# A graph attention layer with a mixture of experts on one core: every third chunk of edges takes no pair of node blocks through the experts

## The chip, the core and the metric

The kernel runs on one core of one Trainium2 chip. The metric is the device time of one execution in microseconds (us), as the median of several runs; less is better. The engines are TensorE (PE in the profile, PEld for its weight loads), VectorE (DVE), ScalarE (ACT), GpSimd (POOL) and SyncE (SP). A "q" behind an engine's name is its sequencer, which handles branches and registers.

## The reference

There are 3750 nodes of 256 features and 60000 edges, sorted by target node. The first part is a graph attention layer with 8 edge types and 4 heads, the second a mixture of 8 experts with the best two weighed in:

```python
feat_all = jnp.einsum('ni,rhid->rnhd', layernorm(x), conv_weights)
feat_src_e = feat_all[edge_type, edge_src]
el = jnp.sum(feat_src_e * attn_l[edge_type], axis=-1)
er = jnp.sum(feat_all[edge_type, edge_dst] * attn_r[edge_type], axis=-1)
e = jax.nn.leaky_relu(el + er, negative_slope=0.2)
ex = jnp.exp(e - jax.ops.segment_max(e, edge_dst)[edge_dst])
alpha = ex / jax.ops.segment_sum(ex, edge_dst)[edge_dst]
x = x + jax.ops.segment_sum(alpha[..., None] * feat_src_e, edge_dst) + h_bias
t = layernorm(x)                       # tokens of the second part
rw, re = top_k(softmax(t @ router_w.T), 2)       # rw then sums to one
out = t
for e in range(8):
    out = out + combine[:, e:e+1] * (gelu(t @ w1[e] + b1[e]) @ w2[e] + b2[e])
x = x + out
```

## The kernel before

The first stage, up to about 340 us, computes the features of all nodes for all 8 edge types and stores them in memory. The change lies in the second stage.

The edges are laid out in 528 slots of up to 128 edges, sorted by target. The nodes are 30 blocks ("windows") of 128, and each slot belongs to one window. Low windows have few edges and high windows many, so early chunks move through two or more windows and late ones through less than one. 24 slots make a chunk, and there are 22 chunks. I call them chunk 0 to chunk 21. For each chunk:

- GpSimd gathers the source rows of its 24 slots (L943), one indirect DMA a slot, into one of three buffers, `G_first`, `G_second` and `G_third`. It refills half a buffer once TensorE has used those slots (the wait for `s_use` at L936).
- VectorE and ScalarE compute the attention weights of the chunk ahead: `logits`, `row_maxima`, `carries` and `shifted` on VectorE, `rescale` and `weights` on ScalarE. They are steps of the chunk before, interleaved with its matmuls, and TensorE takes part with small transposes (`steps`, L1056, called at L1141). The first, `turn_logits` (L1032), comes after 3 of the 12 slot pairs, so all of the next chunk's gathers must have landed by then.
- The gathered rows are weighed in place, four slots at a time: the first 16 by VectorE (`weigh`, L1364) and the last 8 by ScalarE (L1236). VectorE also makes the 0/1 matrices `OH` of targets (`places`, L1354).
- TensorE sums the weighed rows by target node (L1136) into a PSUM bank that is opened (L1020) and closed (L1024) for each "cell", the part of a window that lies in the chunk. ScalarE copies the finished cell out (L1171) and VectorE merges the first one of a chunk with the chunk before (L1497 to L1505).

After each chunk each of the three engines calls `pairs` (L912): if the windows done so far hold a pair of windows not yet handled, one such pair goes through `window`. It takes the pair through router and norm and the pair before it through the 8 experts: matmuls L1065 (up) and L1079 (down), gelu L1204, and the weighed sum L1385. There are 15 pairs. I call them pair 0 to pair 14. At most one is taken a chunk; those left at the end run in `last_pairs` (L919), followed by a closing `window(NV)` for the last pair's experts.

The chunks are a loop of 7 turns with 3 chunk bodies each, one for each buffer (`DEPTH` is 3, and `b` is 0, 1 or 2). Chunk 21 is a fourth body behind the loop, with `b` equal to 0. The branch at L915 jumps over the pair's code when there is none to take; the branch at L1149 (L1258 on ScalarE) closes the loop. All three engines keep their own copy of the counter `done` and of the decision, and the condition at L915 is a comparison of registers.

Of the kernel before, what the change touches and what calls it, by code (L numbers as in the profile page):

```python
# [51 lines left out]
def gnn_moe(nc, x, edges, dst, conv_w, attn_l, attn_r, h_bias, router_w, w1, b1, w2, b2, out):  # L52
# [14 lines left out]
    DEPTH = 3  # L67
# [23 lines left out]
    with ExitStack() as ctx:  # L91
# [719 lines left out]
        with ExitStack() as c4:  # L811
# [100 lines left out]
            def pairs(eng, done, hi, body):  # L912

                lo = eng.snap(done, min_val=0, max_val=NV - 1)
                with eng.If(lo < (hi >> 1)):  # L915
                    body(nc.s_assert_within(lo, 0, NV - 1, skip_runtime_bounds_check_because="a pair of windows"))
                    eng.reg_add(done, done, 1)
# [5 lines left out]
            with nc.Block() as block:  # L923
# [77 lines left out]
                def _(eng):  # L1001
                    eng.wait_ge(s_z, 5)
                    cell = eng.alloc_register("open_cell")
                    done = eng.alloc_register("windows_done")
# [4 lines left out]
                    def load_cells(c):  # L1009
                        eng.reg_mov(packed, eng.value_load(chunk_cells[0:1, bass.ds(c, 1)], min_val=0,  # L1010
                                                           max_val=2 ** (CP2 + 5) - 1))

                    def bank_of(at):
                        return psh[:, bass.ds((at & 1) * 512, ROW)]

                    def open_cell():
                        at = eng.snap(cell, min_val=0, max_val=NW + NC)

                        eng.wait_ge(s_bank, at + 1)
                        eng.matmul(bank_of(at), zero16[0:1, 0:P], zero16[0:1, :], start=True, stop=False)  # L1020

                    def close_cell():
                        at = eng.snap(cell, min_val=0, max_val=NW + NC)
                        eng.matmul(bank_of(at), zero16[0:1, 0:P], zero16[0:1, :], start=False, stop=True)\  # L1024
                           .then_inc(s_win, 1)
                        eng.reg_add(cell, cell, 1)
# [90 lines left out]
                    def chunk(c, b, last=False):  # L1117
                        now = eng.snap(packed, min_val=0, max_val=2 ** (CP2 + 5) - 1)
                        fresh = now >> 5

                        open_cell()
                        for q in range(CP2):
                            if q > 0:
                                with eng.If((fresh >> q) & 1):
                                    close_cell()
                                    open_cell()
                            at = eng.snap(cell, min_val=0, max_val=NW + NC)
                            if q % 2 == 0:
                                eng.wait_ge(s_wt, c * (CP2 // 2) + q // 2 + 1)
                                if q // 2 < WV:  # L1130
                                    eng.wait_ge(s_g, c * WV + q // 2 + 1)
                                else:
                                    eng.wait_ge(s_ga, c * (C // 4 - WV) + q // 2 - WV + 1)
                            for u in range(2):
                                j = 2 * q + u
                                eng.matmul(bank_of(at), OH[:, j, :], G[b][:, j, :], start=False, stop=False)\  # L1136
                                   .then_inc(s_use, 1)
                            if q == 9 and not last:
                                load_cells(c + 1)
                            if q % 3 == 2 and not last:  # L1140
                                steps[q // 3](c + 1)  # L1141
                        close_cell()
                        pairs(eng, done, now & 31, lambda v: window(v, v))

                    load_cells(0)
                    for st in steps:
# [2 lines left out]
                    with eng.Fori(0, TURNS) as i:  # L1149
                        for b in range(DEPTH):  # L1150
                            chunk(i * DEPTH + b, b)
# [5 lines left out]
                def _(eng):  # L1157
# [4 lines left out]
                    done = eng.alloc_register("windows_done")  # L1162
# [59 lines left out]
                    def chunk(c, b, last=False):  # L1222
                        now = eng.value_load(chunk_cells[0:1, bass.ds(c, 1)], min_val=0, max_val=2 ** (CP2 + 5) - 1)
                        fresh = now >> 5
                        eng.reg_add(win_of, win_of, fresh & 1)


                        eng.reg_mov(to, STAGE)
                        eng.wait_ge(s_mg, c * 3 + 3)
                        if not last:  # L1230
                            breaks(c + 1)

                        eng.wait_ge(s_x3, c + 1)
                        for j in range(4 * WV, C):
                            for h in range(H):
                                ws = eng.activation(G[b][:, j, h * HD:(h + 1) * HD], G[b][:, j, h * HD:(h + 1) * HD],  # L1236
                                                    ACT.Copy, scale=G[b][:, j, D + h:D + h + 1])
                            if j % 4 == 3:
                                ws.then_inc(s_ga, 1)
                        for q in range(CP2):  # L1240
                            if q > 0:
                                with eng.If((fresh >> q) & 1):
                                    copy_cell()
                                    eng.reg_add(win_of, win_of, 1)
                                    eng.reg_add(to, win_of, 2)
                            if last:
                                continue
                            if q == 8:
                                rescale(c + 1)
                            if q == 11:  # L1250
                                weights(c + 1, (b + 1) % DEPTH)
                        copy_cell()
                        pairs(eng, done, now & 31, lambda v: window(v, v))

                    breaks(0)
                    rescale(0)
# [9 lines left out]
                def _(eng):  # L1266
# [11 lines left out]
                    done = eng.alloc_register("windows_done")  # L1278
# [193 lines left out]
                    def chunk(c, b, i, last=False):  # L1472
                        ahead = c + 1, (b + 1) % DEPTH, i + (b + 1) // DEPTH
                        if not last:
                            logits(*ahead)
                        places(c, 2)
                        weigh(c, b, 3)
                        places(c, 3)
                        if not last:
                            row_maxima(*ahead)  # L1480
                        places(c, 4)
                        places(c, 5)
                        info = eng.value_load(chunk_info[0:1, bass.ds(c, 1)], min_val=0, max_val=2 ** 15 - 1)
                        if not last:
                            carries(*ahead)
                            shifted(*ahead)
                        if not last:
                            for q in range(2):
                                places(c + 1, q)
                            weigh(c + 1, (b + 1) % DEPTH, 0)  # L1490

                        first = nc.s_assert_within(info & 31, 0, NW - 1,
                                                   skip_runtime_bounds_check_because="a window")
                        acc = hacc[:, bass.ds(first + 2, 1), :]

                        eng.wait_ge(s_bank, ((info >> 5) & 31) + (info >> 10) + 3)
                        eng.tensor_tensor(acc[:, :, 0:D].rearrange("p a (h d) -> p (a h) d", h=H),  # L1497
                                          acc[:, :, 0:D].rearrange("p a (h d) -> p (a h) d", h=H),
                                          resc[:, b, :].unsqueeze(2).to_broadcast([P, H, HD]),
                                          ALU.mult).then_inc(s_mg, 1)  # L1500
                        eng.tensor_tensor(acc[:, :, D:ROW].rearrange("p a h -> p (a h)"),
                                          acc[:, :, D:ROW].rearrange("p a h -> p (a h)"), resc[:, b, :],
                                          ALU.mult).then_inc(s_mg, 1)
                        eng.wait_ge(s_mg, c * 3 + 5)
                        eng.tensor_tensor(acc, acc, hacc[:, STAGE:STAGE + 1, :], ALU.add).then_inc(s_mg, 1)  # L1505
                        eng.wait_ge(s_mg, c * 3 + 6)
                        if not last:
                            for q in range(1, 3):
                                weigh(c + 1, (b + 1) % DEPTH, q)
                        pairs(eng, done, info & 31, lambda v: window(v, v))  # L1510

                    for q in range(2):
                        places(0, q)
# [58 lines left out]
```

## Time and profile before

| | |
|---|---|
| median of 3 runs | 1260.26 us (1259.1 to 1262.24) |
| profiled execution, its own time | 1256.92 us |
| profiled execution, span of the core | 1254.8 us |
| mean granted TensorE clock | 0.941 |
| busy: TensorE, VectorE, GpSimd, ScalarE | 1077.5, 791.2, 587.3, 504.5 us |

The span runs from the first to the last instruction. The rows further down are of the profiled execution. A bracket such as [1.24 <-issue] behind a row says how long the engine stood idle before it, and what ended that; "issue" means that nothing which the profile shows was waited for. The granted clock is 1.00 at 2.4 GHz and 0.50 at 1.2 GHz.

### The profile page before, as it was taken

What the parts mean: (1) busy time and instruction counts of PE and PEld (TensorE: products, weight loads), DVE (VectorE), ACT (ScalarE), POOL (GpSimd) and SP (SyncE); (2) the same over time, 40 slices, a digit from 0 to 9 for tenths busy, and PEclk for the clock granted to TensorE, in tenths of its full rate; (3) what the DMA queues carried; (4) which work ended last, traced back from release to release, by engine and by line L of the source; (5) the groups of instructions that cost most, each with busy time, mean ns of one, the idle gap of its engine ahead of it and who ended that gap; (6) DMA issues with size and microseconds to landing.
All of it is one profiled execution on the core that took longest, in us unless ns stands there. A gap on an engine that the chain in (4) does not pass through costs nothing.

```text
span 1254.8 us, 21403 instructions
## 1 busy us (share of the span) xinstructions
PE 1077.5 (86%) x4886; PEld 782.5 (62%) x4887; DVE 791.2 (63%) x2156; ACT 504.5 (40%) x1491; POOL 587.3 (47%) x613
## 2 busy tenths in 40 slices
PE   5798999993055999999999998997899799696898
PEld 2355455551033877877877877875678576484687
DVE  7826499994344676576676675676566667565552
ACT  3455322221033344345345345345443536335342
POOL 1113000003677776654564564564866577775000
PEclk9899999997567999999999999999899899898899
DMA  7565767664653334322332232332333333337000
GB/s 249 166 171 183 198 233 241 254 256 133 167 177 100 107 97 112 90 82 75 86 86 75 81 94 75 82 90 75 96 108 90 84 96 104 100 96 88 3 2 14
DMA packets 74394, 147.96 MB, mean 118 GB/s; under 512 B 23257, under 2 KB 47999, under 8 KB 70895
## 3 DMA queue, kind: packets, MB, share of 16 engines
q0 software_dynamic: 25664, 71.30, 22.2%
q1 hardware_dynamic: 34127, 42.60, 10.7%
q10 hardware_dynamic: 14432, 31.95, 7.5%
q8 instruction: 85, 1.39, 0.5%
q14 instruction: 86, 0.70, 0.2%
HBM read 105.77 MB, written 40.05 MB: 116 GB/s over the span
## 4 chain that ended last, share of the span: by engine, by line
PE 54%; POOL 8%; issue 7%; DVE 2%; ACT 1%; DMA 1%; ACTq 0%; DVEq 0%; POOLq 0%
PE ph L1065 17%; PE py L1079 16%; PE psh L1136 15%; POOL G_third L943 4%; POOL G_second L943 2%; POOL G_first L943 2%; PE psW L1097 1%; ACT G_first L1236 1%; PE psW L1113 1%; PE psh L1024 1%; DMA G_first<-node_rows,ir 1%; PE psW L1106 0%; DVE xo L1385 0%; PE psh L1020 0%; PE psS L1045 0%
## 5 line engine op out<-in xcount | busy, mean ns | idle before, releaser
L1079 PE MATMUL py<-w2s,hT 128*128 128x256 f32 x1024 | 243.0, 380 | 0.0
L1065 PE MATMUL ph<-hacc,w1s 128*128 (+1 forms) x1024 | 242.6, 382 | 0.1
L506 PE MATMUL psf<-wsb,xnT 128*128 128x512 f32 x480 | 234.5, 616 | 0.0
L1385 DVE SCALAR_TENSOR_TENSOR xo<-py,comb,xo 128x256 f32 (+1 forms) x256 | 112.6, 480 | 184.2 <-PE py L1079 182.7
L1079 PEld LDWEIGHTS py<-w2s,hT 128*128 128x128 f32 x1024 | 193.4, 190 | 25.7
L1065 PEld LDWEIGHTS ph<-hacc,w1s 128*128 128x128 f32 x1024 | 189.6, 190 | 30.9 <-issue 5.7
L1204 ACT ACTIVATE hT<-ph,b1s 128x256 f32<-128x256 f32 x256 | 107.0, 468 | 237.6 <-PE ph L1065 237.6
L943 POOL DMA_INDIRECT G_third<-node_rows,ir x168 | 178.9, 1065 | 50.2 <-issue 49.0
L943 POOL DMA_INDIRECT G_second<-node_rows,ir x168 | 176.5, 1051 | 50.5 <-issue 48.5
L943 POOL DMA_INDIRECT G_first<-node_rows,ir x168 | 172.8, 1028 | 50.0 <-issue 48.1
L451 ACT COPY fsb<-psf 128x512 f32<-128x512 f32 x120 | 70.4, 586 | 153.0 <-PE psf L506 146.6
L506 PEld LDWEIGHTS psf<-wsb,xnT 128*128 128x128 f32 x480 | 84.4, 194 | 65.9 <-issue 65.4
L1136 PE MATMUL psh<-G_first,OH 128*128 128x260 f32 x384 | 107.6, 431 | 8.0 <-issue 6.5
L370 POOL DMA_INDIRECT G_first<-node_rows,ir x24 | 22.7, 947 | 181.0 <-DMA node_rows<-fsb 174.0
L1136 PE MATMUL psh<-G_third,OH 128*128 128x260 f32 x336 | 89.6, 412 | 11.5 <-issue 8.2
L1136 PEld LDWEIGHTS psh<-G_first,OH 128*128 128x128 f32 x384 | 77.5, 213 | 30.1 <-issue 17.4
L1136 PE MATMUL psh<-G_second,OH 128*128 128x260 f32 x336 | 87.2, 404 | 5.6 <-issue 4.8
L1354 DVE TENSOR_TENSOR OH<-iota_f,dloc 128x512 f32<-128x512 f32 x132 | 86.1, 679 | 0.0
L1136 PEld LDWEIGHTS psh<-G_third,OH 128*128 128x128 f32 x336 | 62.5, 199 | 28.8 <-issue 19.0
L1136 PEld LDWEIGHTS psh<-G_second,OH 128*128 128x128 f32 x336 | 61.4, 195 | 22.2 <-issue 13.4
L940 POOL TENSOR_TENSOR ir<-el_idx,zero_i 128x12 int32<-128x12 int32 x42 | 11.1, 264 | 130.8 <-PE psh L1136 130.3
L1032 PE MATMUL psS<-ident,elog 128*96 128x128 f32 x22 | 7.3, 330 | 71.3 <-DVE elog L1298 70.3
(255 smaller groups left out, 1330.8 us busy)
## 6 DMA issues: line engine op xcount, KB each, us to landing
node_rows<-fsb ACTq DMA_DIRECT2D x24, 1040.0 KB, 4.8
dlb<-slot_targets SPq DMA_DIRECT2D x33, 512.0 KB, 4.1
node_rows<-fsb ACTq DMA_DIRECT2D x5, 1024.0 KB, 6.5
residual_rows<-xt SPq DMA_DIRECT2D x5, 768.0 KB, 4.6
xin<-residual_rows SPq DMA_DIRECT2D x15, 256.0 KB, 2.8
out_dram<-xo SPq DMA_DIRECT2D x14, 256.0 KB
xt<-in_x_dram SPq DMA_DIRECT2D x4, 768.0 KB, 5.1
G_first<-node_rows,ir POOLq DMA_INDIRECT x192
```

Of the source, the lines that this page charges most:

```text
L370: eng.indirect_dma_start(G_first[:, j, :], None, feat_rows, bass.IndirectOffsetOnAxis(ap=ir2[:, j // HALF, j % HALF:j % HALF + 1], axis=0) ...
L451: eng.copy(fsb[:, b, 2 * c:2 * c + 2, 0:D], feature_bank(t, c)[:, :].rearrange("p (r d) -> p r d", r=2)).then_inc(s_fa, 1)
L506: mm = eng.matmul(feature_bank(t, c)[:, :], xnT[:, t % TR, k, :], wsb[:, k, 2 * c:2 * c + 2, :].rearrange("p r d -> p (r d)"), start=(k == ...
L943: eng.indirect_dma_start(G[q // 2][:, q % 2 * HALF + j, :], None, feat_rows, bass.IndirectOffsetOnAxis(ap=ir2[:, q, j:j + 1], axis=0))\
L1024: eng.matmul(bank_of(at), zero16[0:1, 0:P], zero16[0:1, :], start=False, stop=True)\
L1065: mm = eng.matmul(ph[e % 2][:, hh * J * P:(hh + 1) * J * P] .rearrange("p (j n) -> p j n", j=J), w1s[:, k, e, hh * P:(hh + 1) * P], hacc[: ...
L1079: mm = eng.matmul(py[e % 2][:, j * D:(j + 1) * D], hT[:, e % 2, hh, j, :], w2s[:, hh, e, :], start=(hh == 0), stop=(hh == KD - 1))
L1097: mm = eng.matmul(psB[:, j, :], cT[:, j, :], b2s[:, :], start=True, stop=True)
L1136: eng.matmul(bank_of(at), OH[:, j, :], G[b][:, j, :], start=False, stop=False)\
L1204: eng.activation(hT[:, e % 2, hh, :, :].rearrange("p j n -> p (j n)"), ph[e % 2][:, hh * J * P:(hh + 1) * J * P], ACT.Gelu, bias=b1s[:, e, ...
L1354: eng.tensor_tensor(OH[:, 4 * q:4 * q + 4, :], iota_f[:, :].unsqueeze(1).to_broadcast([P, 4, P]), dloc[:, bass.ds(c * C + 4 * q, 4)].unsqu ...
L1385: eng.scalar_tensor_tensor(acc, py[e % 2][:, j * D:(j + 1) * D], comb[:, bass.ds(r * J + j, 1), e], acc, ALU.mult, ALU.add).then_inc(s_ya, 1)
```

## The change

The call of `pairs` behind a chunk is now made only where `b` is not `DEPTH - 1`, on TensorE, ScalarE and VectorE alike. `b` is known when the program is built, so the third chunk body of the loop has neither the comparison nor the pair's code. The chunks concerned are 2, 5, 8, 11, 14, 17 and 20.

```diff
@@ TensorE, chunk
                         close_cell()
-                        pairs(eng, done, now & 31, lambda v: window(v, v))
+                        if b != DEPTH - 1:
+                            pairs(eng, done, now & 31, lambda v: window(v, v))
@@ ScalarE, chunk
                         copy_cell()
-                        pairs(eng, done, now & 31, lambda v: window(v, v))
+                        if b != DEPTH - 1:
+                            pairs(eng, done, now & 31, lambda v: window(v, v))
@@ VectorE, chunk
                             for q in range(1, 3):
                                 weigh(c + 1, (b + 1) % DEPTH, q)
-                        pairs(eng, done, info & 31, lambda v: window(v, v))
+                        if b != DEPTH - 1:
+                            pairs(eng, done, info & 31, lambda v: window(v, v))
```

On TensorE, the end of the loop's third chunk body before: the last slot's matmul and the last transpose, the close of the cell (L1024), then the comparison and the branch over the pair's code, which begins at L1062.

```order
L1136 MATMUL psh<-G_third,OH 128x260 x2
L1054 MATMUL psS<-ident,wrow 128x96
L1024 REGISTER_ALU
L1024 ISA
L1024 MATMUL psh<-zero 128x260
L1026 ISA
L915 REGISTER_ALU x2
L915 COMPARE_AND_BRANCH
L1062 ISA
L1065 ISA
L1065 MATMUL ph<-hacc,w1s 128x256
```

And the end of the pair's code in that body before, where the loop closes and the first chunk body begins again:

```order
L1079 MATMUL py<-w2s,hT 128x256 x3
L917 REGISTER_ALU
L915 UNCONDITIONAL_BRANCH
L1149 REGISTER_ALU
L1149 COMPARE_AND_BRANCH
L1118 ISA
L1020 REGISTER_ALU
L1020 ISA
L1020 MATMUL psh<-zero 128x260
```

The same place of the changed kernel (the loop's line is now L1150):

```order
L1136 MATMUL psh<-G_third,OH 128x260 x2
L1054 MATMUL psS<-ident,wrow 128x96
L1024 REGISTER_ALU
L1024 ISA
L1024 MATMUL psh<-zero 128x260
L1026 ISA
L1150 COMPARE_AND_BRANCH
L1118 ISA
L1020 REGISTER_ALU
L1020 ISA
L1020 MATMUL psh<-zero 128x260
```

The 64 rows from the comparison to the end of the pair's code are gone, and the loop's branch stands directly behind the close of the cell.

On ScalarE, the end of the same chunk body before: the last cell is copied out (L1171), then come the comparison and the pair's code, which begins with a table load.

```order
L1190 COPY G_first<-psS 128x4x24
L1168 ISA
L1171 REGISTER_ALU
L1171 ISA
L1171 COPY hacc<-psh 128x260
L1173 ISA
L915 REGISTER_ALU x2
L915 COMPARE_AND_BRANCH
L1195 ACT_TABLE_LOAD
```

And of the changed kernel, where each line number is one or two higher:

```order
L1191 COPY G_first<-psS 128x4x24
L1169 ISA
L1172 REGISTER_ALU
L1172 ISA
L1172 COPY hacc<-psh 128x260
L1174 ISA
L1260 COMPARE_AND_BRANCH
L1224 TENSOR_LOAD chunk_cells
```

Here too the loop's branch now follows the copy of the last cell at once.

## Rows read from the trace of the kernel before

**Rows 1.** The page's first line.

```profile
span 1254.8 us, 21403 instructions
```

**Rows 2.** Busy time by stretches: length, each engine, granted clock, DMA share, GB/s.

```profile
534.40:580.30 45.90, 44.63 (x209) 36.01 (x208) 30.07 (x97) 21.23 (x63) 25.17 (x26) 1.00 0.30 82
...
1043.30:1057.50 14.20, 13.18 (x59) 9.44 (x59) 11.29 (x39) 8.92 (x37) 8.99 (x10) 1.00 0.43 124
...
1130.50:1145.50 15.00, 13.66 (x62) 9.75 (x61) 11.54 (x39) 9.29 (x38) 11.81 (x12) 1.00 0.73 101
...
440.90:1191.10 750.20, 682.92 (x3097) 543.45 (x3096) 479.49 (x1496) 340.67 (x1076) 453.96 (x458) 0.96 0.34 86
```

**Rows 3.** Groups of TensorE's instructions from 440.9 to 1191.1 us.

```profile
L1065 PE MATMUL ph<-hacc,w1s 128*128 x832 | 197.2, 382 | 0.1
...
L1136 PE MATMUL psh<-G_third,OH 128*128 128x260 f32 x336 | 89.6, 412 | 11.5 <-issue 8.2 <-DVE G_third L1364 2.8
...
L1020 PE MATMUL psh<-zero 1*128 1x260 bf16 x43 | 12.4, 289 | 34.2 <-issue 32.4 <-ACT hacc L1171 1.1
```

**Rows 4.** Groups of GpSimd's instructions from 440.9 to 1191.1 us.

```profile
L943 POOL DMA_INDIRECT G_third<-node_rows,ir x144 | 154.2, 1071 | 43.2 <-issue 42.0 <-PE psh L1136 0.9 <-POOL ir L940 0.3
...
L940 POOL TENSOR_TENSOR ir<-el_idx,zero_i 128x12 int32<-128x12 int32 x35 | 9.3, 265 | 130.7 <-PE psh L1136 130.3
```

**Rows 5.** Single branches of TensorE's sequencer: ns min/median/max, start us.

```profile
L1149 PEldq COMPARE_BRANCH  x1: 3329/3329/3329, 761.8 to 761.8; - x1
...
L915 PEldq COMPARE_BRANCH  x1: 4362/4362/4362, 871.5 to 871.5; - x1
...
L1149 PEldq COMPARE_BRANCH  x1: 4779/4779/4779, 876.0 to 876.0; - x1
...
L915 PEldq COMPARE_BRANCH  x1: 361/361/361, 1056.8 to 1056.8; - x1
...
L1149 PEldq COMPARE_BRANCH  x1: 4928/4928/4928, 1077.6 to 1077.6; - x1
```

**Rows 6.** TensorE in order of time: start us, length us, [idle before].

```profile
626.92 0.28 PE L1020 MATMUL psh<-zero 1*128 1x260 bf16 x1 [1.00 <-issue]
...
881.20 0.39 PE L1020 MATMUL psh<-zero 1*128 1x260 bf16 x1 [8.99 <-issue]
881.73 5.03 PE L1136 MATMUL psh<-G_first,OH 128*128 128x260 f32 x12
...
995.85 0.39 PE L1020 MATMUL psh<-zero 1*128 1x260 bf16 x1 [8.44 <-issue]
...
1082.93 0.39 PE L1020 MATMUL psh<-zero 1*128 1x260 bf16 x1 [8.53 <-issue]
...
1130.75 2.90 PE L1136 MATMUL psh<-G_second,OH 128*128 128x260 f32 x12
...
1147.10 2.02 PE L1136 MATMUL psh<-G_third,OH 128*128 128x260 f32 x8 [1.37 <-DVE G_third L1364]
1152.40 2.10 PE L1136 MATMUL psh<-G_third,OH 128*128 128x260 f32 x4 [3.29 <-issue]
1160.15 0.45 PE L1032 MATMUL psS<-ident,elog 128*96 128x128 f32 x1 [5.65 <-DVE elog L1298]
1160.91 5.38 PE L1136 MATMUL psh<-G_third,OH 128*128 128x260 f32 x12 [0.31 <-issue]
...
1176.99 0.39 PE L1020 MATMUL psh<-zero 1*128 1x260 bf16 x1 [3.38 <-issue]
1177.48 13.51 PE L1136 MATMUL psh<-G_first,OH 128*128 128x260 f32 x48
```

**Rows 7.** VectorE in order of time, in chunk 20.

```profile
1159.48 0.26 DVE L1295 TENSOR_TENSOR eraw<-G_first,er_all 128x96 f32<-128x96 f32 x1 [9.33 <-DMA G_first<-node_rows,ir]
```

**Rows 8.** Busy time by stretches as in rows 2, short ones behind two loop ends.

```profile
881.20:886.20 5.00, 4.86 (x12) 3.68 (x13) 0.00 (x0) 4.01 (x17) 3.95 (x5) 0.51 0.42 108
...
625.00:630.00 5.00, 3.54 (x16) 2.04 (x14) 3.85 (x15) 1.34 (x7) 0.00 (x0) 1.00 0.24 67
```

## The prediction

> **What bounds the kernel now.** I read the page's head first, for the span of 1254.8 us [rows 1]. The change touches only the second half, the loop over 22 chunks, so I then read the busy time by stretches. I number the chunks 0 to 21 and the pairs 0 to 14; chunk 2 opens at 440.9 us, and up to there both kernels run the same chunks with the same pair. From there to the last slot matmul of chunk 21, at 1191.1, it is 750.2 us, and TensorE is busy in 682.9 of them [rows 2]. A chunk followed by a pair takes 45.9 us and TensorE works in 44.6 of them; a chunk alone takes 14.2 or 15.0 us [rows 2]. A pair is thus 45.9 - 15 = 30.9 us. All 13 pairs of the stretch (832 records of the up projection, 64 a pair) are TensorE's time [rows 3].
>
> Beside it GpSimd gathers: one row gather costs (154.2 + 43.2) / 144 = 1.37 us with its idle time, 24 of them 33 us. It stood still for 130.3 us, waiting for TensorE to free a buffer [rows 4]. So TensorE bounds the paired chunks (45.9 against 33) and the gathers bound a run of chunks without a pair (15 against 33). Before, pairs are taken as early as allowed, so the end of the loop has hardly any: chunk 18 has the last, and 19, 20 and 21 have none. There chunk 20 stands still, because it must turn the logits of chunk 21, whose last gather lands 9.33 us late for VectorE [rows 7].
>
> The third thing to see is the stall behind unpaired chunks. TensorE's rows in order of time show 8.99 us of nothing between chunks 11 and 12 [rows 6]. Its sequencer spends them in two branches: 4.36 us to jump over the pair's code, then 4.78 us to jump back to the loop's start. The same loop branch behind the pair of chunk 8 takes 3.33 us, mostly under the matmuls still queued, and a jump over the pair code at the middle chunk 0.36 us [rows 5].
>
> **The change part by part.** The third copy of the chunk body (chunks 2, 5, 8, 11, 14, 17, 20) loses its pair code and its comparison. Before, pairs 0 to 13 follow chunks 1 to 10, 12, 13, 15 and 18; each is taken as soon as its windows are done, so no pair can go earlier. With every third chunk barred they follow chunks 1, 3, 4, 6, 7, 9, 10, 12, 13, 15, 16, 18, 19 and 21. Each lands no earlier than before, so the windows are ready. Chunk 21 is in the copy behind the loop and takes pair 13; pair 14 and the closing pass stay behind all chunks in both. No work is saved: both kernels run 20 chunks and 13 pairs after 440.9 us. The comparison is one of idle time and clock.
>
> Removed:
> 1. Idle at chunk openings: 32.4 us in the stretch under "issue" [rows 3]. It holds 8.99, 8.44 and 8.53 at chunks 12, 15, 18, 3.38 at chunk 21 [rows 6], and the rest of about 3 behind the pairs of chunks 2, 5 and 8.
> 2. Waits in chunks 17 and 20: 2.8 us for weighed rows [rows 3], and in chunk 20 3.29 and 5.65 us of gather delay [rows 6]. Together 11.8 us. A later pair stands before or between these chunks, so the gathers have caught up.
> 3. The slow clock behind these stalls. Twelve slot matmuls take 2.90 us at full clock; behind the stall of chunk 12 they take 5.03, so 2.1 are lost, and I put the same on chunks 15 and 18. Chunk 20 loses 5.38 - 2.90 and about 1 on the four that took 2.10. Chunk 21's 48 take 13.51 against 4 x 2.90, 1.9 lost [rows 6]. With 1 for chunk 17 that is 12.7 us.
> The three make 56.9 us. As a check: 13 x 30.9 + 19 x 14.8 + 11.6 = 694.5, and 750.2 less this is 55.7.
>
> Added:
> 4. Six bare loop ends (behind chunks 2, 5, 8, 11, 14, 17). No matmuls of a pair cover the branch, so its whole length becomes idle time: at chunk 11 two branches of 9.14 us gave a gap of 8.99. The length lies between the 3.33 behind a pair and the 4.93 behind a jump, the least and the most of the six that went back [rows 5]; I take 4.3, nearer to the upper end because gathers are under way at every bare loop end, as they were behind the jumps: 6 x 4.3 = 25.8 us, and 20 to 30 by the bounds.
> 5. The clock at these six. At the loop end behind a pair, with 1.00 us idle [rows 6], the granted clock stayed at 1.00; after 8.99 us it was 0.51 (the 1.2 GHz level) for the next 5 us [rows 8]. A gap of 4.3 is between. The nearest row is 3.38 us before chunk 21, and its matmuls ran slow [rows 6]. So I charge 2.2 us each, 13.2 us; the bounds are nothing and 5.
> 6. Chunk 21 now follows chunk 20 with no gap, so it waits for its first weighed rows as chunk 20 does (1.37 us [rows 6]), and for ScalarE's, which are weighed one after another: 3 us. Chunk 3 opens 28 us earlier and may wait 1 us for chunk 4's gathers. Together 4, between 1 and 7.
> The missing comparison on VectorE and ScalarE I put at nothing: ScalarE reloads its own loop under TensorE's gap, and in 45.9 us ScalarE is busy for 21.2 and VectorE for 30.1 [rows 2]. The jump over the pair at chunk 0 stays; its copy lies at the same place.
>
> Item 5 is where the Trainium skill speaks against this change. "TensorE: Matmul & The Clock Gate", section "Why this matters for your kernels", says in my words that one idle gap between bursts of matmuls, if long enough, brings the low clock back. By that rule all six loop ends pay; by the rows of the short gaps alone none would, and the sum would differ by those 13.2 us.
>
> Sum: 56.9 - 25.8 - 13.2 - 4.0 = 13.9 us gained. The profiled execution took 1256.9 us for a span of 1254.8, so it would become 1243.0 and 1240.9. The median before is 1260.3, 3.3 above the profiled one; on the median the forecast is 1246.4, which I give as 1246.
>
> **The rivals.**
> - A, the forecast: spread pairs, six uncovered branches, clock falls each time: 1246. With branches of 3.3 or 4.9 us and clock losses of 1.5 or 3 us it is 1236 to 1256.
> - B, the clock stays up at the six loop ends. For it: no fall at 1.00 us. Against it: slow matmuls behind 3.38. Without item 5: 1260.3 - 27.1 = 1233.
> - C, the gathers take over. A cycle of three chunks lasts 2 x 45.9 + 15 + 4.3 + 2.2 = 113 us on TensorE and 3 x 33 = 99 us on GpSimd, so 14 us are in hand in each; against it stand the 130.3 us of waiting [rows 4]. If one wait like chunk 20's 9 us stays: 1255.
> - D, slower. Mechanism: the bare loop end costs more than a short gap. With a branch of 4.9 us and the clock at half for the whole of a stretch as long as chunk 12's, 5 us lost, six make 59.4; 56.9 - 59.4 - 4 = -6.5, so 1267. It decides from 8.8 us a loop end, (56.9 - 4) / 6. For it: 8.99 us was seen, though for two branches. Against it: one branch is half of that.
> - E, the branch back becomes cheap, since the loop's code is shorter by a third, like the 0.36 us of one jump [rows 5]. Then items 4 and 5 go: about 1209. Against it: the six loop branches that went back took 3.33 to 4.93 us. "Runtime: NRT & Kernel Launch", section "Instruction fetch mechanics", has the rule in whose terms this is a question: a branch to a page not held waits for a fetch. The trace agrees as far as it has both kinds, 4.36 and 0.36 us.
> - F, the change moves nothing because the same number of pairs is left behind the loop (one in both). That is true of the count, but not of item 2 and the stalls: it would need new idle time equal to the old, which is D at its point of decision.
>
> **How the numbers follow.** A 0.60, B 0.20, C 0.06, D with F 0.09, E 0.05. The predicted time is A's. The range 1229 to 1257 holds A, B with a cheaper branch, and C; what it leaves out is E and D, some 0.14. A measurement of this kernel can tell about 0.3% from no change, here 3.8 us. Faster: A but for a sliver, B, E and half of C, 0.86; within 0.3%: 0.07; slower: 0.07.
>
> **What would show it.** Step 1: the opening of chunks 12, 15 and 18 idles for 3.3 to 4.9 us rather than 8.5 to 9, and chunk 3, 6 and 9 idle for as long rather than 1. Step 2: no wait for the logits of chunk 21 and no gather delay in chunk 20; GpSimd waits for TensorE up to the end. Step 5: granted clock near 0.5 behind each loop end. Chunk 21 ends near 1145 us and its pair near 1177. I am wrong if a loop end costs over 8.8 us, if GpSimd's waits vanish, or if a chunk between two pairs takes longer than 15 us. The weakest number is the clock's 2.2 us, then the length of a bare loop branch.

## The result, and the profile after

The change makes the kernel faster: 1226.45 us (4 runs, 1222.59 to 1227.13) against 1260.24 us before, a ratio of 0.9724 with a 95% interval of 0.970 to 0.9748. A second series gave 0.9701 (0.9676 to 0.9726). The forecast was 1246 us and its range began at 1229: the direction was right, the gain of 34 us is more than twice the 14 forecast, and the time lies outside the range.

The page of the changed kernel begins:

```profile
span 1225.3 us, 21333 instructions
```

The schedule is the one forecast. Busy time by stretches (length, then PE, PEld, DVE, ACT, POOL, granted clock, DMA share, GB/s): chunk 2 alone, chunk 3 behind the first bare loop end, chunk 10 with its pair, chunk 8 alone, chunk 9 behind a loop end, chunk 12 behind one, chunk 21, and the whole stretch from the opening of chunk 2 to the end of pair 13.

```profile
442.20:457.40 15.20, 14.02 (x64) 9.88 (x63) 11.43 (x39) 9.46 (x39) 11.98 (x13) 1.00 0.36 99
457.40:481.50 24.10, 18.27 (x63) 11.91 (x61) 14.21 (x37) 10.21 (x41) 19.46 (x19) 0.79 0.35 92
...
733.40:778.60 45.20, 44.06 (x207) 35.87 (x206) 30.31 (x97) 20.94 (x62) 33.08 (x34) 1.00 0.41 109
670.70:685.20 14.50, 13.37 (x62) 9.66 (x61) 11.38 (x39) 9.11 (x38) 5.25 (x6) 1.00 0.26 73
685.20:702.70 17.50, 13.97 (x61) 9.40 (x59) 13.91 (x37) 9.72 (x40) 13.67 (x14) 1.00 0.34 93
...
793.70:811.40 17.70, 13.92 (x61) 9.40 (x59) 13.85 (x37) 9.67 (x40) 14.17 (x14) 1.00 0.34 92
1116.60:1131.20 14.60, 12.96 (x51) 10.23 (x49) 7.97 (x11) 8.45 (x34) 0.00 (x0) 0.88 0.01 3
442.20:1162.10 719.90, 679.69 (x3099) 539.12 (x3099) 478.10 (x1491) 341.43 (x1078) 456.54 (x458) 0.99 0.34 88
```

The same 20 chunks and 13 pairs that took 750.2 us [rows 2] take 719.9. TensorE's busy time differs by 3.2 us alone, so the rest of the gain in this stretch, 27 us, is idle time that is gone. A chunk with a pair still takes 45.2 us. Chunks 9 and 12, each behind a bare loop end, take 17.5 and 17.7 us, about 3 more than chunks 8 and 11 ahead of them (14.5 and 15.1), and not the 6.5 that steps 4 and 5 charged. Chunk 3 is longer, 24.1 us where it took 15.7 before, and so is chunk 6, 20.8 us at a granted clock of 0.84.

Where the idle time of TensorE went is in the groups of its instructions over this stretch (busy and mean, then idle before and who ended it):

```profile
L1065 PE MATMUL ph<-hacc,w1s 128*128 x834 | 197.8, 382 | 0.0
L1136 PE MATMUL psh<-G_first,OH 128*128 128x260 f32 x336 | 92.3, 423 | 17.9 <-DVE G_first L1366 10.8 <-issue 5.8 <-DVE OH L1356 0.6
...
L1020 PE MATMUL psh<-zero 1*128 1x260 bf16 x43 | 11.9, 278 | 2.1 <-ACT hacc L1172 1.3
...
L1045 PE MATMUL psS<-downe,onesr 1*128 1x4 f32 x38 | 7.3, 260 | 2.0 <-ACT downe L1185 1.9
L1032 PE MATMUL psS<-ident,elog 128*96 128x128 f32 x19 | 6.0, 316 | 6.2 <-DVE elog L1300 5.5
```

The 32.4 us under "issue" at the openings of cells [rows 3] are gone but for less than 1 us. In their place stand 10.8 us at seven chunks, waiting for VectorE to weigh the first rows, and smaller waits for ScalarE (1.3 and 1.9) and for the next chunk's logits (5.5, of which 3.16 in chunk 3). That last wait is not in every execution: a second profile of the same kernel (that of the second series, experiment 8) lacks it, and has 1.8 us in all for the logits.

GpSimd's wait for a buffer fell from 130.3 us [rows 4] to 44.5. Its last gather is issued at 1067.9 us in place of 1151.4: with a chunk without a pair in every three, buffers come free sooner, and it no longer stands behind a long run of pairs:

```profile
L940 POOL TENSOR_TENSOR ir<-el_idx,zero_i 128x12 int32<-128x12 int32 x35 | 8.2, 233 | 45.0 <-PE psh L1136 44.5
```

One bare loop end, that between chunks 8 and 9, on TensorE in order of time:

```profile
685.05 0.28 PE L1024 MATMUL psh<-zero 1*128 1x260 bf16 x1
685.17 0.27 PE L1020 MATMUL psh<-zero 1*128 1x260 bf16 x1
687.01 3.28 PE L1136 MATMUL psh<-G_first,OH 128*128 128x260 f32 x12 [1.56 <-DVE G_first L1366]
690.62 0.31 PE L1032 MATMUL psS<-ident,elog 128*96 128x128 f32 x1 [0.34 <-DVE elog L1300]
```

The next chunk opens with no gap. Its sequencer's branch, and the branch over the pair's code at chunk 0, which the change left as it was:

```profile
L1150 PEldq COMPARE_BRANCH  x1: 207/207/207, 684.3 to 684.3; - x1
...
L915 PEldq COMPARE_BRANCH  x1: 4290/4290/4290, 380.2 to 380.2; - x1
```

The loop branch takes 0.21 us where it took 3.33 to 4.93 [rows 5]. That was rival E, to which I gave one chance in twenty. But E's time, 1209, is wrong too: the time came out near B's 1233. So two things had to be explained: why the branch is cheap, and why the time is not lower still.

### The profile page after: what moved, and what is told of

Read it like the earlier page. It is cut to its first block, busy times and chain, and to the rows that moved or that the text cites. A ratio compares the mean times of both kernels' runs of the same rounds, so it can differ in the third digit from the quotient of the medians.

```text
span 1225.3 us, 21333 instructions
## 1 busy us (share of the span) xinstructions
PE 1074.6 (88%) x4886; PEld 778.4 (64%) x4887; DVE 791.2 (65%) x2156; ACT 503.9 (41%) x1491; POOL 590.1 (48%) x613
## 4 chain that ended last, share of the span: by engine, by line
PE 56%; issue 5%; POOL 5%; ACT 3%; DVE 2%; ACTq 1%; DMA 0%; DVEq 0%; POOLq 0%
PE ph L1065 19%; PE py L1079 18%; PE psh L1136 14%; POOL G_second L943 3%; ACT G_first L1237 2%; POOL G_third L943 2%; PE psW L1097 1%; PE psW L1113 1%; PE psh L1024 1%; PE psW L1106 1%; PE psS L1045 1%; DVE xo L1387 1%; PE psS L1032 0%; DVE elog L1300 0%; PE psh L1020 0%
## 5 line engine op out<-in xcount | busy, mean ns | idle before, releaser
L943 POOL DMA_INDIRECT G_third<-node_rows,ir x168 | 189.3, 1127 | 50.5 <-issue 49.7
L943 POOL DMA_INDIRECT G_second<-node_rows,ir x168 | 173.0, 1030 | 49.5 <-issue 47.9
L943 POOL DMA_INDIRECT G_first<-node_rows,ir x168 | 169.7, 1010 | 49.1 <-issue 46.3
L1136 PE MATMUL psh<-G_first,OH 128*128 128x260 f32 x384 | 107.6, 429 | 19.1 <-DVE G_first L1366 10.8
L370 POOL DMA_INDIRECT G_first<-node_rows,ir x24 | 22.8, 951 | 181.0 <-DMA node_rows<-fsb 174.0
L1136 PE MATMUL psh<-G_third,OH 128*128 128x260 f32 x336 | 84.7, 395 | 5.5 <-issue 5.1
L1136 PEld LDWEIGHTS psh<-G_third,OH 128*128 128x128 f32 x336 | 59.6, 189 | 21.4 <-issue 12.3
L1237 ACT ACTIVATE G_first<-G_first 128x64 f32<-128x64 f32 x256 | 61.9, 332 | 1.7 <-DVE hacc L1507 1.7
```

Source lines behind the costliest of these rows:

```text
L370: eng.indirect_dma_start(G_first[:, j, :], None, feat_rows, bass.IndirectOffsetOnAxis(ap=ir2[:, j // HALF, j % HALF:j % HALF + 1], axis=0) ...
L943: eng.indirect_dma_start(G[q // 2][:, q % 2 * HALF + j, :], None, feat_rows, bass.IndirectOffsetOnAxis(ap=ir2[:, q, j:j + 1], axis=0))\
```

## The experiments

**1. Is the branch cheap because the loop is short?** Counted in the built programs, with four instructions for a matmul on 4-byte data and two for a transpose or a 2-byte one, as the trace records them, TensorE's loop had 1963 instructions before and has 1634 now. This kernel adds 82 matmuls to each of the two pair copies, which never run.

```diff
+                        def padded(v):
+                            window(v, v)
+                            if not last:
+                                with eng.If((v >> 5) & 1):      # v is below 15
+                                    for _ in range(82):
+                                        eng.matmul(psW[:, 0:ROW], zero16[0:1, 0:P], zero16[0:1, :],
+                                                   start=True, stop=True)
+
                         if b != DEPTH - 1:
-                            pairs(eng, done, now & 31, lambda v: window(v, v))
+                            pairs(eng, done, now & 31, padded)
```

> The changed kernel with TensorE's loop body made as long again as before the change (1970 instructions against 1634; before 1963), by 82 small matmuls behind the pair's code in the first and second chunk body, under a condition that is never true. Schedule and work are those of the changed kernel. Theory R (the loop's code now stays in TensorE's instruction memory, so the loop branch needs no fetch): the loop branch is back at 3.3 to 4.9 us from 0.2, the six bare loop ends idle for about 4 us, the clock falls behind them, and the time goes from 1226 to 1240 to 1250, which is where the forecast stood. Theory S (the branch is cheap because of where it stands, directly behind a chunk, and the length of the loop plays no part): loop branch 0.2 us and 1226 to 1228 us.

Measured: 1230.72 us (ratio to before 0.9783, 0.9756 to 0.981). The loop branch and the opening of chunk 9 in this kernel:

```profile
L1159 PEldq COMPARE_BRANCH  x1: 3693/3693/3693, 683.0 to 683.0; - x1
```

```profile
687.20 0.28 PE L1020 MATMUL psh<-zero 1*128 1x260 bf16 x1 [3.10 <-issue]
687.64 2.49 PE L1136 MATMUL psh<-G_first,OH 128*128 128x260 f32 x8 [0.17 <-DVE G_first L1375]
690.55 2.06 PE L1136 MATMUL psh<-G_first,OH 128*128 128x260 f32 x4 [0.42 <-issue]
```

The slow branch is back, so theory R holds for the cause. The time missed R's 1240 to 1250 by far: the fetch is worth 4 us by the medians, 7 by the ratios, and 6.4 where both kernels ran on one chip (experiment 8). The padding brings one branch of its own behind each pair, of 0.23 to 0.45 us. The groups of the same 20 chunks and 13 pairs show the sizes:

```profile
L1136 PE MATMUL psh<-G_first,OH 128*128 128x260 f32 x336 | 93.2, 429 | 7.4 <-issue 5.0 <-DVE G_first L1375 2.1
...
L1020 PE MATMUL psh<-zero 1*128 1x260 bf16 x43 | 11.8, 275 | 18.9 <-issue 18.2
...
L1045 PE MATMUL psS<-downe,onesr 1*128 1x4 f32 x38 | 7.2, 258 | 0.0
L1032 PE MATMUL psS<-ident,elog 128*96 128x128 f32 x19 | 5.6, 297 | 2.0 <-DVE elog L1309 1.3
```

Six loop ends idle for 18.2 us, 3.0 a piece. The wait for the weighed rows fell from 10.8 to 2.1, because VectorE weighs them while the code is fetched. The wait for the logits fell from 5.5 to 1.3, and that for ScalarE's `downe` from 1.9 to nothing. So the fetch costs 18 us and hides nearly 15 in these two executions, 4.2 of it the logits, most of which the second profile of the changed kernel does not wait for. In the 5 us behind the opening of chunks 9 and 12 the clock was 0.68 and 0.66 of full; the slot matmuls (2.49 for eight where 2.02 is normal, 2.06 for four where 1.14 is) lost 1.4 us at chunk 9. From its opening chunk 9 lasts 16.0 us; before it took 15.8, of which 0.85 was a wait for ScalarE that is absent here, so by the lengths it lost about 1 us. I put the loss at 1 to 1.4 us each:

```profile
687.20:692.20 5.00, 4.41 (x13) 2.96 (x14) 4.33 (x7) 4.01 (x18) 4.08 (x4) 0.68 0.30 81
798.10:803.10 5.00, 4.82 (x15) 3.77 (x16) 4.07 (x7) 3.79 (x17) 4.09 (x4) 0.66 0.27 71
```

How often code was fetched shows in the page's line of the instruction queue, in packets and MB, before and after:

```profile
q8 instruction: 85, 1.39, 0.5%
```

```profile
q8 instruction: 24, 0.39, 0.1%
```

The padded kernel has 85 again, and as TensorE's code alone differs there, this is TensorE's queue. The loop is gone back over six times, so the 61 packets are about ten for each return. "Runtime: NRT & Kernel Launch" of the Trainium skill, section "Instruction fetch mechanics", gives TensorE an instruction memory of 2048 instructions that is filled in blocks of 256, and says that a branch to code that is not held waits for a fetch. The trace agrees on the blocks and the wait: 1.39 MB in 85 packets is 16 KB each, and the branch that takes 3.69 us comes with the packets. On how much is held the measurement decides. The 1963 instructions are fewer than 2048 and are fetched again each turn; on the other side, the section lets a taken branch go without a fetch only within two such blocks, and the loop of 1634, over six blocks long, returns in 0.21 us.

**2. How short must it be?** The same with 25 matmuls in place of 82, 1742 instructions.

> The padded kernel with 25 small matmuls in each pair's code in place of 82: TensorE's loop has 1742 instructions, against 1634 of the changed kernel and 1970 of the padded one. It touches 8 blocks of 256 instructions; the changed kernel touches 7 and the padded one 9. If 8 blocks are held, the loop branch takes 0.2 us and the time is that of the changed kernel, 1226; if the block fetched ahead pushes the first one out, it takes 3.3 to 4.9 us, and the time is 1230 to 1231.

Measured: 1228.34 us (0.9756, 0.9729 to 0.9784). The page of this profile has 58 packets, and the loop branch takes 3.5 to 3.9 us at all six returns (the 76 ns are its last execution, which does not go back):

```profile
L1159 PEldq COMPARE_BRANCH  x7: 76/3730/3908, 456.2 to 1118.1; - x7
```

A loop of 1742 instructions is fetched again, by the packets nearly six blocks a return, and the changed kernel's of 1634 is not. Whether the border is one of touched blocks, 7 held and 8 not, is not shown: it rests on my count of where blocks begin, and the same kind of count failed for half of the jumps in experiment 7. No run has the padding's added branch in a loop of 1634 either; that the length brings the fetch back, and not this branch, rests on the kernel before, which has no such branch and fetches at 1963. The time is 2 us under the expected 1230 to 1231.

**3. Is it the spread of the pairs at all?** The kernel before with the new schedule alone: the third body keeps its code and its comparison, which never holds. The same edit stands on all three engines.

```diff
-                        pairs(eng, done, now & 31, lambda v: window(v, v))
+                        pairs(eng, done, now & (1 if b == DEPTH - 1 else 31), lambda v: window(v, v))
```

> The kernel before with the new schedule alone: the third chunk body keeps the pair's code and the comparison, but the comparison never lets a pair through. If the gain came from spreading the pairs, this is as fast as the changed kernel, 1226 us. If it came from the code that is gone, each of the six loop ends now has a jump over the pair's code and a loop branch, 8.5 to 9 us idle and about 2 us of slow clock, six times where it was three: 1260 - 57 + 6 x 11 + 4 = 1270 to 1276 us, slower than before.

Measured: 1262.93 us (1.0047, 1.0014 to 1.0079). Not as slow as the estimate, but 0.5% slower than before: with the jump in place, spreading the pairs gains nothing. The waits for gathers at the end are traded for stalls at six loop ends, 55.4 us where the kernel before had 32.4 under "issue" [rows 3]:

```profile
L1020 PE MATMUL psh<-zero 1*128 1x260 bf16 x43 | 12.6, 293 | 56.0 <-issue 55.4
```

The opening of chunk 9 in this kernel shows one of them. Twelve matmuls then take 4.66 us where 2.90 are normal [rows 6], so the clock costs 1.8:

```profile
696.42 0.39 PE L1020 MATMUL psh<-zero 1*128 1x260 bf16 x1 [8.37 <-issue]
696.92 4.66 PE L1136 MATMUL psh<-G_first,OH 128*128 128x260 f32 x12
```

From here to the padded kernel, which lacks the jump and still fetches at the loop branch, it is 32 us. TensorE's idle time at cell openings alone falls by 37, from 55.4 to 18.2. So of the 36 us between this kernel and the changed one, 32 come with the pair's code gone from the loop end, and the cheap loop branch is the smaller part. The comparison and the jump went on ScalarE and VectorE as well, and no run takes TensorE's alone.

**4. What is left at a loop end: ScalarE's own loop branch?** ScalarE's loop written out in full.

```diff
                     weights(0, 0)
-                    with eng.Fori(0, TURNS) as i:
+                    for i in range(TURNS):
```

> The changed kernel with ScalarE's loop written out in full, so that ScalarE has no loop branch. What is left at the loop ends of the changed kernel is 1.6 us until VectorE has weighed the first rows and, later in the chunk, idle time of 1 to 2 us. Theory A (ScalarE's 3.3 to 4 us at its own loop end delay its 32 scalings and so TensorE's last 8 slots and cell copies): that idle time goes, 1.5 to 2.5 us at six places, 1226 becomes 1212 to 1218. Theory V (VectorE's chain of merge, weighing and logits is what TensorE waits for): nothing moves, 1225 to 1228.

Measured: 1218.2 us (0.968, 0.9654 to 0.9705), at the upper end of theory A. The changed kernel's ScalarE at the loop end between chunks 8 and 9 stands still for 3.31 us before the copies that open its chunk, so its scalings end at 697.4 and it copies the cell only then:

```profile
685.56 0.38 ACT L1172 COPY hacc<-psh  x1
689.24 0.30 ACT L1179 CAST bkc<-brkt 96x129 f32 x1 [3.31 <-issue]
689.45 0.26 ACT L1181 CAST flc<-flag 1x96 f32 x1
689.62 7.74 ACT L1237 ACTIVATE G_first<-G_first 128x64 f32<-128x64 f32 x32
697.27 0.38 ACT L1172 COPY hacc<-psh  x1
```

Written out, ScalarE waits 1.72 us for VectorE's merge at such a place, and nothing is left under "issue"; the page's other instruction queue, q14, moves 66 packets in place of 79. The rows are of the loop end between chunks 14 and 15:

```profile
892.94 0.38 ACT L1172 COPY hacc<-psh  x1
895.03 0.30 ACT L1179 CAST bkc<-brkt 96x129 f32<-96x129 bf16 x1 [1.72 <-DVE hacc L1507]
```

So ScalarE's loop mattered too, and its stall was a fetch of code. VectorE's chunks are written out in both kernels, and it has no such stall.

**5. Another body without pairs.** The first in place of the third, on all three engines: `if b != 0:` for `if b != DEPTH - 1:`.

> The changed kernel with the first chunk body barred in place of the third. TensorE's loop has the same length, so it stays in memory under theory R, and pairs follow chunks 1, 2, 4, 5 and so on up to 20; chunk 21 has none. Loop ends now lie behind a pair, so ScalarE's loop branch is hidden; the jump over the pair at chunk 0 (3.8 us) is gone. Left at each unpaired chunk are the 1.6 us for the first weighed rows. Expected 1212 to 1220 us. If the loop ends cost nothing in the changed kernel beyond VectorE's chain: 1222 to 1226, the jump at chunk 0 alone.

Measured: 1231.8 us (0.9786, 0.9767 to 0.9806). A miss: slower than the changed kernel. I had taken a loop end behind a pair as covered. It is not on ScalarE, shown here at the end of chunk 11's pair and the start of chunk 12:

```profile
825.65 0.29 ACT L1220 ACTIVATE second<-second,zrow 128x2 f32<-128x2 f32 x1 [1.00 <-DVE second L1454]
829.72 0.30 ACT L1179 CAST bkc<-brkt 96x129 f32 x1 [3.77 <-issue]
...
837.77 0.38 ACT L1172 COPY hacc<-psh  x1
838.04 0.29 ACT L1185 ACTIVATE downe<-down_m,zrow 1x4 f32<-1x4 f32 x1
```

ScalarE finishes the pair at 825.9, TensorE at 826.7, and TensorE runs into the late ScalarE in the middle of the chunk, behind which the clock falls as well (eight matmuls in 3.16 us):

```profile
838.47 0.35 PE L1045 MATMUL psS<-downe,onesr 1*128 1x4 f32 x2 [1.36 <-ACT downe L1185]
...
841.02 3.16 PE L1136 MATMUL psh<-G_first,OH 128*128 128x260 f32 x8 [0.26 <-issue]
```

Now two chunks in three pay: the one behind the loop end for ScalarE, the one behind an unpaired chunk for VectorE's weighed rows. TensorE waits 8.9 us in all for VectorE's rows in `G_second` and 6.3 for ScalarE's `downe`. In the changed kernel both fall on the same chunk and overlap.

The loop branch of this kernel shows one thing more:

```profile
L1150 PEldq COMPARE_BRANCH  x7: 76/216/4737, 485.9 to 1152.8; - x7
```

The loop has 1634 instructions here too, and five of the six returns take 0.21 to 0.23 us, but the one behind chunk 8 takes 4.74, and the page has 32 packets in place of 24. The kernel of experiment 6, of the same length, has one such return, of 4.62 us behind chunk 11, and 32 packets as well. So a length of 1634 does not by itself keep every return cheap; what makes one slow stays open. It is not what set this kernel back: TensorE stood idle for 2.3 us at that opening, and the kernel of experiment 6 has such a stop as well and is 13 us faster.

**6. That version with ScalarE written out.** The edits of 4 and 5 together.

> The first chunk body barred in place of the third, and ScalarE's loop written out in full. With ScalarE's loop branch in place, barring the first body gave 1231.8 us: the loop end behind a pair was not covered, since ScalarE ends a pair 1 us before TensorE, fetches for 3.8 us, then scales for 7.7 us, and TensorE waited 1.4 us for a step that stands behind that and lost clock, about 2.5 us at each of six loop ends. Without the loop branch that goes: 1214 to 1219 us. If the waits had another cause than ScalarE's fetch, 1228 to 1232.

Measured: 1218.65 us (0.9678, 0.9651 to 0.9705), 13 us less than in experiment 5, as expected if ScalarE's fetch was the cause of the waits.

**7. The kernel before with TensorE's loop written out.**

```diff
                     eng.wait_ge(s_fw, FW)
-                    with eng.Fori(0, TURNS) as i:
+                    for i in range(TURNS):
```

> The kernel before with TensorE's loop over the chunks written out in full, so that TensorE has no loop branch; the jumps over the pair's code stay. Code is fetched in blocks, and a jump of some 325 instructions is cheap where it ends in the next block and slow where it passes a whole one: by the places of the jumps in the program that makes chunks 0 and 11 slow (3.5 to 4.4 us) and chunks 14, 16, 17, 19, 20 and 21 cheap (0.3 to 0.5 us). If a jump's cost goes by the chunk body instead, chunks 14, 17 and 20 stay slow. The gathers from chunk 17 on run without a pause from the middle of chunk 14, so what is saved behind it is lost again waiting for the gathers of chunk 21: 1245 to 1252 us. If the gathers bind less than that: 1235.

Measured: 1249.24 us (0.9919, 0.9888 to 0.995), in the range expected. The reason holds: with no pair behind chunks 16, 17 and 19, TensorE waits 11.9 us in chunk 18 and 6.2 in chunk 20 for logits whose gathers land late, and what was saved is mostly lost again. The places of the jumps did not come out. Slow were those at chunks 0, 14, 16 and 20 (3.4 to 4.0 us), cheap those at 11, 17, 19 and 21 (0.3 to 0.8). Two of them, at chunks 11 and 14:

```profile
L915 PEldq COMPARE_BRANCH  x1: 339/339/339, 873.4 to 873.4; - x1
...
L915 PEldq COMPARE_BRANCH  x1: 3971/3971/3971, 982.1 to 982.1; - x1
```

It is not the chunk body that decides, since copies of one body stand on both sides. My count of blocks was right for four of the eight (0, 17, 19 and 21) and wrong for 11, 14, 16 and 20, so what makes a jump slow stays open.

**8. Do fetch and waits overlap?** ScalarE written out and TensorE's loop padded with 82 matmuls, beside the other three on one chip, five rounds each.

> ScalarE's loop written out in full, and TensorE's loop padded to 1970 instructions so that it fetches at each loop end again. In the changed kernel the padding cost only 4 us, and the theory is that the fetch of 3.1 us ran beside the waits for VectorE (1.6 us) and ScalarE (1 to 2 us) which stand there anyway. With ScalarE's gone the same padding should cost more: 6 x (3.1 - 1.6) and some clock, 9 to 14 us over the 1218 of the version without padding, so 1227 to 1232. If the padding's cost does not depend on ScalarE, 1222.

Measured in its first series: 1228.13 us (0.9747, 0.9719 to 0.9774). The four of the second series, with what was expected of each and then the result:

> The changed kernel once more, now on one chip with the three that follow, to compare them two and two. 1226 us.

> The changed kernel with TensorE's loop padded. If the fetch runs beside waits for VectorE and ScalarE that stand at the loop end anyway, it is 3 to 6 us over the changed kernel; if it adds up in full (6 x 3.1 us and some clock), 18 or more.

> The changed kernel with ScalarE's loop written out in full: 7 to 10 us under the changed kernel.

> ScalarE's loop written out in full and TensorE's loop padded. If ScalarE's delay hides part of TensorE's fetch, the padding costs more here than on the changed kernel: 9 to 13 us over the version with ScalarE written out alone, 3 to 6 there. If it hides nothing, both paddings cost the same.

| second series | median us | ratio to before (95%) |
|---|---|---|
| changed kernel | 1223.15 | 0.9701 (0.9676 to 0.9726) |
| and TensorE's loop padded | 1229.59 | 0.976 (0.9737 to 0.9784) |
| changed kernel, ScalarE written out | 1217.55 | 0.9658 (0.9633 to 0.9683) |
| and TensorE's loop padded | 1227.58 | 0.9747 (0.9721 to 0.9774) |

The padding costs 6.4 us in the first pair and 10.0 in the second. Both are far from the 18 and more of a plain sum, which is shown. The difference between 6.4 and 10.0 goes the way that the overlap with ScalarE predicts, but the intervals are some 3 us on either side, so it is not shown by the times.

## Why the prediction was wrong, point by point

- **What bounds the kernel, and the schedule: right.** TensorE bounds the loop; pairs stand where forecast; the last gather is issued at 1068 us and not at 1151, well ahead of chunk 20, which loses no time on it.
- **Removed, steps 1 to 3: right in what goes.** The gaps, the waits of chunk 20 and the slow clock there are absent. One reading was loose: the 3.29 us in chunk 20 were called gather delay, and the row marks them "issue". Experiment 3 shows that step 1 needed the code to go.
- **Added, step 4: the step that failed, in kind and in size.** It took the loop branch as always a fetch, 4.3 us. In the changed kernel it takes 0.21 us, since the shorter loop stays in TensorE's instruction memory (experiments 1 and 2, and the 24 packets in place of 85). Even with the fetch put back the gap is 3.0 us: the branch takes 3.7 and starts 1.1 us before TensorE's last matmul ends. So 6 x 1.3 = 8 us were too much even then, and all 25.8 without the fetch.
- **Step 5: mis-sized.** 2.2 us of slow clock each. With a gap of 3.0 it is 1 to 1.4, which makes 5 to 7 us too much at six places. In the changed kernel the granted clock is 1.00 through chunks 9 and 12, and lower in chunks 3 (0.79), 6 (0.84) and 21 (0.88). The price came from the stretch behind 8.99 us and from chunk 21, and neither was like a gap of 3.0 us in a loop that is otherwise busy. The rule of the Trainium skill in "TensorE: Matmul & The Clock Gate", section "Why this matters for your kernels", that idle gaps bring the low clock back, agrees with the 3.0 us gaps of the padded kernel (0.68) and does not come into play in most of the changed kernel's chunks.
- **Step 6: low.** It knew the wait for weighed rows at chunk 21 alone. That wait stands at all seven chunks behind an unpaired one, 10.8 us in all, and was hidden under the gaps that step 4 assumed. In the profiled execution chunk 3 waits 3.16 us for chunk 4's logits and not 1, and is slow behind it: 24.1 us in all; a second profile lacks this wait. With nothing for steps 4 and 5, the 33.8 us gained leave 56.9 - 33.8 = 23 us for this step, where 4 were charged: that is an estimate which holds if the 56.9 of steps 1 to 3 do.
- **Sum.** Of the 20 us missed, the absence of the fetch makes 4.3 (first series) to 6.4 (second), and steps 4 and 5 at the sizes that the padded kernel shows 13 to 15.
- **The rivals.** E named the mechanism and was dismissed because all six loop branches in the trace were slow. All six belonged to a loop of one length, so they spoke of that length only. Its price left out what the fetch covered. B came closest to the time by luck in part: the clock did stay up at most loop ends, but B kept the 4.3 us of idle time at each, which were not there, and did not have the waits that were. D needed over 8.8 us a loop end; a bare one costs 3.0 idle and 1 to 1.4 of clock even with the fetch. Only with the jump in place, at 55.4 / 6 = 9.2 us idle each, does the new schedule come out slower (experiment 3, 1.0047).
- ScalarE's reload "under TensorE's gap" at nothing: right only while there is a gap. Without it, it costs 5.6 us (experiment 8) to 8 (experiment 4).

## What to carry to other kernels

Before pricing a change that adds or removes code in a hardware loop, count the loop's instructions on each engine, and look at the packets of the instruction queue and at the duration of the branches; here a loop branch's price changed with the length of the loop's code, and a jump's with its place. When a stall goes, list what the other engines were doing under it: here three delays stood at one point, and removing the longest, 18 us, gained 4 to 7. The best version found here writes out the loop of ScalarE as well: 1218 us, 3.2 to 3.4% less than before.

## What the runs showed of the hardware that was not expected

- A TensorE loop of 1634 instructions returns in 0.21 us, but for one return in six, of 4.7 and 4.6 us, in each of two other kernels of that length (experiments 5 and 6); one of 1742 in 3.5 to 3.9, one of 1963 or 1970 in 3.3 to 5.6. The instruction queue moves 24 (32 in those two), 58 and 85 packets of 16 KB.
- A jump of about 325 instructions takes 0.3 to 0.8 us or 3.3 to 4.6, for the same code at different places.
- ScalarE's branches are recorded at 0.05 us, and the 3.3 to 4.6 us of its fetch show only as idle time behind them, marked "issue".
